# The last two odd token blocks of a MoE-and-attention kernel are finished by ScalarE and GpSimd instead of VectorE

**Trace summary.** One profiled execution on the slowest core, in us unless ns is written; L12 is line 12 of the kernel. 1 busy time (PEld: TensorE's weight loads), 2 busy tenths in 40 slices (PEclk: granted clock), 3 DMA queues, 4 the chain that ended last, 5 costly groups with the idle time before them and its releaser, 6 DMA issues.

```text
span 520.2 us, 10686 instructions
## 1 busy us (share of the span) xinstructions
PE 503.9 (97%) x3329; PEld 452.3 (87%) x3329; DVE 349.2 (67%) x922; ACT 276.6 (53%) x815; POOL 279.8 (54%) x371
## 2 busy tenths in 40 slices
PE   8899999999899999999999999999999999999994
PEld 4687999987798998999998989989988788899984
DVE  5788766589465675865846847758548668766646
ACT  3984566614462663646636636546455465466540
POOL 1896777741862571651744716716532243677750
PEclk9999999999999999999999999999999999999999
DMA  8961333252001001010010010010001230233336
GB/s 278 372 202 44 108 104 103 102 173 71 14 8 60 1 23 60 20 59 1 20 60 0 20 60 2 18 60 20 0 2 40 82 123 0 80 105 102 102 122 205
DMA packets 20128, 39.41 MB, mean 76 GB/s; under 512 B 2944, under 2 KB 10496, under 8 KB 20096
## 3 DMA queue, kind: packets, MB, share of 16 engines
q1 hardware_dynamic: 15680, 26.92, 15.5%
q0 software_dynamic: 4416, 12.06, 7.2%
HBM read 29.80 MB, written 9.18 MB: 75 GB/s over the span
## 4 chain that ended last, share of the span: by engine, by line
PE 83%; DVE 7%; DMA 4%; issue 2%; POOL 1%; SPq 1%; ACT 1%; POOLq 0%; DVEq 0%
PE bank L183 20%; PE bank L185 19%; PE bank L184 19%; PE bank L1708 5%; PE bank L1720 4%; PE bank L1707 3%; PE bank L1749 3%; PE bank L1144 2%; DVE x_res L975 2%; DMA xn<-y_by_token 2%; DMA wgu_r<-in_wgu 1%; PE bank L189 1%; PE bank L1747 1%; PE bank L190 1%; DVE xn L237 1%
## 5 line engine op out<-in xcount | busy, mean ns | idle before, releaser
L1452 POOL TENSOR_TENSOR s_a<-s_a,rr_a 128x128 f32<-128x128 f32 x64 | 25.8, 403 | 133.3 <-DVE rr_a L1569 132.5
L1502 ACT ACTIVATE s_a<-s_a,mn_a 128x128 f32<-128x128 f32 (+1 forms) x128 | 57.1, 458 | 18.6 <-DVE mn_a L1563 18.3
L183 PE MATMUL bank<-xT_h,area_h 128*128 128x512 f32 x124 | 51.3, 414 | 0.0
L1495 ACT ACTIVATE qk_a<-bank,bias_a 128x512 f32<-128x512 f32 x32 | 22.1, 690 | 51.2 <-PE bank L185 48.5
L185 PE MATMUL bank<-xT_h,area_l 128*128 128x512 f32 x124 | 48.6, 392 | 0.0
L184 PE MATMUL bank<-xT_l,area_h 128*128 128x512 f32 x124 | 48.5, 391 | 0.0
L571 POOL DMA_INDIRECT xn<-x_normed,tok_i_f x38 | 37.2, 980 | 20.2 <-issue 9.7
L1517 ACT ACTIVATE area_h<-bank,bias_a 128x256 fp32r<-128x256 f32 x64 | 29.1, 480 | 29.3 <-PE bank L1749 28.6
L1551 DVE TENSOR_SCALAR qk_a<-bank,bias_a 128x512 f32<-128x512 f32 x32 | 24.0, 750 | 29.9 <-PE bank L185 29.9
L1563 DVE TENSOR_REDUCE mn_a<-s_a 128x1 f32<-128x128 f32 (+1 forms) x128 | 39.2, 347 | 2.2
L1559 DVE SCALAR_TENSOR_TENSOR s_a<-bank,cst 128x384 f32<-128x384 f32 x64 | 35.2, 549 | 8.1 <-PE bank L1708 8.0
(11 more groups left out here) (210 smaller groups left out, 1713.5 us busy)
## 6 DMA issues: line engine op xcount, KB each, us to landing
area<-in_wqkv SPq DMA_DIRECT2D x8, 768.0 KB, 4.1
area_r<-in_w SPq DMA_DIRECT2D x16, 256.0 KB, 4.0
w_r<-in_w SPq DMA_DIRECT2D x8, 352.0 KB, 7.6
x_normed<-xn SPq DMA_DIRECT2D x4, 512.0 KB, 4.7
area<-in_wo SPq DMA_DIRECT2D x8, 256.0 KB, 2.6
xn<-y_by_token SPq DMA_DIRECT2D x8, 256.0 KB, 3.8
x_res<-in_x_in SPq DMA_DIRECT2D x4, 256.0 KB, 4.5
wgu_r<-in_wgu SPq DMA_DIRECT2D x4, 256.0 KB, 7.6
```

The source lines that it names most:

```text
L183: pe.matmul(psum, lhs[0], rhs[0], start=first, stop=False)
L1502: act.activation(s[b][:, cols], s[b][:, cols], ACT.Exp, bias=mn[:, b, t:t + 1], scale=-1.0, accum_out=rs[:, b, t:t + 1]).then_inc(s_e, 1)
```

**Starting point.**

| | before |
|---|---|
| device time, median of 3 (lowest to highest) | 521.42 us (521.23 to 522.05) |
| the profiled execution's own time / its span | 522.0 us / 520.2 us |
| granted TensorE clock, mean | 0.998 of full speed |
| busy share of the span: PE, VectorE (DVE), ScalarE (ACT), GpSimd (POOL) | 97%, 67%, 53%, 54% |

**Task.**

```python
g, u = jnp.split(x @ shared_gate_up_w.T, 2, axis=-1)
shared = jax.nn.silu(g) * u @ shared_down_w.T
shared = jax.nn.sigmoid(x @ shared_gate_w.T) * shared
...
ye = jnp.einsum('tei,ehi->teh', he, w2)
out = jnp.einsum('teh,te->th', ye, combine.astype(x.dtype)) + shared
...
x = x + 0.5 * _L0_ffn_ref(_layernorm(x, axis=-1), ...)   # first
x = x + _L0_attn_ref(_layernorm(x, axis=-1), ...)
x = x + 0.5 * _L0_ffn_ref(_layernorm(x, axis=-1), ...)   # second; its result is the output
```

**Modification.** In the second feed-forward layer blocks 5 and 7 (`alone`) are no longer VectorE's. ScalarE scales the shared expert's row out of PSUM into `hs` and the two expert rows in place; GpSimd adds the three to `x_res`, one after the other; ScalarE issues the two stores. VectorE keeps blocks 0 to 4 and 6 (`paired`), with the shared term of block 4 added between the expert terms of the first blocks and that of block 6 before the expert terms of 4 and 6. SyncE loads the rows in the order 0, 1, 2, 3, 5, 7, 4, 6 and stores the six paired blocks, each of which now waits for its own last term and no longer for that of its pair. The first layer is as before.

```diff
--- before.py
+++ after.py
@@ -379,6 +379,10 @@
                 s_ye = sem(f"s_ye_{tag}")
                 s_add = s_adds[tag]
                 s_out = None if first else sem("s_out")
+                alone = [] if after else [NT // 2 + 1, NT - 1]
+                paired = [j for j in range(NT) if j not in alone]
+                s_scaled = sem("s_scaled") if alone else None
+                s_lone = sem("s_lone") if alone else None
 
 
                 def ring_uses(m, depth):
@@ -478,7 +482,7 @@
 
                 def pair_added(j):
 
-                    return 2 * TOP_K * (j // 2 + 1)
+                    return 2 * TOP_K * (paired.index(j) // 2 + 1)
 
                 def attention_high(act, t):
 
@@ -535,14 +539,13 @@
 
                     for b in range(YR):
                         sp.wait_ge(s_yst[b], 16 * ring_uses(b + (NM - 1 - b) // YR * YR, YR) + 16)
-                    for j in range(NT):
+                    for j in range(NT) if after else (*range(NT // 2), *alone, *paired[NT // 2:]):
                         sp.dma_start(y_buf(j), yd[VOID * P:, :].rearrange("(t j p) d -> j p t d", t=TOP_K, p=P)[j]
                                      ).then_inc(s_y[Y_BUF[j]], 16)
                     if not first:
-                        for j in range(NT):
-
-                            sp.wait_ge(s_add, pair_added(j))
-                            sp.wait_ge(s_dnv, j + 1)
+                        for j in paired:
+                            sp.wait_ge(s_add, pair_added(j) - 1 + paired.index(j) % 2)
+                            sp.wait_ge(s_dnv, paired.index(j) + 1)
                             sp.dma_start(out[:, j, :], x_res[:, j, :]).then_inc(s_out, 16)
                         sp.wait_ge(s_out, 16 * NT)
 
@@ -588,6 +591,13 @@
                             attention_low(pool, t)
                         for pair in range(2):
                             norm_rstd(pool, after, 0, pair)
+
+                    for at, j in enumerate(alone):
+                        for k, part in enumerate((hs[at][:, 0:D], y_buf(j)[:, 0, :], y_buf(j)[:, 1, :])):
+                            pool.wait_ge(s_scaled, 3 * at + k + 1)
+                            if k:
+                                pool.wait_ge(s_lone, 3 * at + k)
+                            pool.tensor_tensor(x_res[:, j, :], x_res[:, j, :], part, ALU.add).then_inc(s_lone, 1)
 
                 def run_act(act):
                     def highs(place):
@@ -713,6 +723,18 @@
                         shared_high(c)
                     if after:
                         norm_high(act, after, 0, (4, 5))
+
+                    for at, j in enumerate(alone):
+                        act.wait_ge(s_dn, sums(j))
+                        act.activation(hs[at][:, 0:D], out_bank(j), ACT.Identity,
+                                       scale=gates_r[:, 1, j:j + 1]).then_inc(s_scaled, 1)
+                        act.wait_ge(s_y[Y_BUF[j]], y_count(j))
+                        for t, w in enumerate((gates_r[:, 0, j:j + 1], cw2[:, j:j + 1])):
+                            act.activation(y_buf(j)[:, t, :], y_buf(j)[:, t, :], ACT.Identity,
+                                           scale=w).then_inc(s_scaled, 1)
+                    for at, j in enumerate(alone):
+                        act.wait_ge(s_lone, 3 * (at + 1))
+                        act.dma_start(out[:, j, :], x_res[:, j, :]).then_inc(s_out, 16)
 
                 def run_dve(dve):
                     steps = [0]
@@ -965,12 +987,12 @@
                     def add(h):
 
                         a, t = divmod(h, TOP_K)
-                        for j in (2 * a, 2 * a + 1):
+                        for j in paired[2 * a:2 * a + 2]:
                             if t == 0:
                                 dve.wait_ge(s_y[Y_BUF[j]], y_count(j))
                             else:
 
-                                dve.wait_ge(s_add, pair_added(j) - 4 + j % 2 + 1)
+                                dve.wait_ge(s_add, pair_added(j) - 4 + paired.index(j) % 2 + 1)
                             w = gates_r[:, 0, j:j + 1] if t == 0 else cw2[:, j:j + 1]
                             dve.scalar_tensor_tensor(x_res[:, j, :], y_buf(j)[:, t, :], w, x_res[:, j, :],
                                                      ALU.mult, ALU.add).then_inc(s_add, 1)
@@ -982,6 +1004,8 @@
                         shared_low(c)
                     for h in range(NT // 2):
                         add(h)
+                        if h == 1 and not after:
+                            shared_out(paired[NT // 2])
                         if after and h % 2:
 
                             dve.wait_ge(s_add, TOP_K * (h + 1))
@@ -990,14 +1014,17 @@
                             norm_aggr(dve, after, 0, h // 2)
                     if after:
                         norm_apply(dve, after, 0, 0)
-                    for j in (NT // 2, NT // 2 + 1):
-                        shared_out(j)
                     if after:
+                        for j in (NT // 2, NT // 2 + 1):
+                            shared_out(j)
                         norm_apply(dve, after, 0, 1)
+                    else:
+                        shared_out(paired[-1])
                     dve.wait_ge(s_dnv, NT // 2 + 2)
                     add(NT // 2)
                     add(NT // 2 + 1)
-                    add(NT - 2)
+                    if after:
+                        add(NT - 2)
 
                     def last_outs():
                         dve.wait_ge(s_add, TOP_K * NT)
@@ -1007,9 +1034,6 @@
                     if after:
                         norm_low(dve, after, 0, (4, 5))
                         later["adds"], later["outs"] = (lambda: add(NT - 1)), last_outs
-                    else:
-                        add(NT - 1)
-                        last_outs()
 
                 def run_pe(pe):
                     if first:
```

**After the run.** Run time went up by 0.67%.

| | before | changed |
|---|---|---|
| device time, median of 10 | 521.81 us | 525.45 us |
| lowest to highest | 520.86 to 522.91 us | 524.12 to 526.36 us |
| the profiled execution's span | 520.2 us | 523.7 us |

The ratio is 1.0067 (95% interval 1.0054 to 1.0080): the changed kernel is slower by about 3.5 us. The forecast was 1.2 us faster.

What follows compares the result with a forecast made beforehand. VectorE's chain and one store were taken to set the end; 0.95 us from earlier issue and 0.25 us from faster landing gave 1.2 us, from 521.4 to 520.2 us, 8 times in 10 between 519.1 and 521.6 us.

Steps and rivals of the forecast that it cites:

- VectorE's chain and one store set the end: Last 13 us: VectorE works until 516.4 us, the last store is issued at 516.5 us and lands 3.3 us later.
- 515.5 us: End of block 7's new chain: 513.05 + 0.4 + 3 x 0.68 us, with its store issued at 515.55 us.
- landing 0.25 us faster: Last store's landing at the kernel's end: it travels more alone, which saves a further 0.25 us.
- The step on the issue: Last store, block 7's, at the kernel's end: issued at 515.55 us instead of 516.5 us, 0.95 us saved.
- Three of 0.62 us with short hand-overs: Block 7's chain: three dependent GpSimd additions of 0.62 us, with 0.05 to 0.1 us for each hand-over.
- VectorE was to end near 514.8 us: VectorE's end: six operations fewer; last loads land near 513.4 us, then about three operations follow.
- The feared side: Stores issued by ScalarE: if its first start or land about 2 us later than SyncE's, the kernel takes 522.5 us.

**Why the prediction was wrong.**

**The main cause.** The slowdown is the wait of the final barrier for GpSimd's drain: at the end of the program each engine has an instruction DRAIN, and then all engines meet at a barrier. GpSimd's drain ended 7.6 us after its last instruction in all six profiles, whatever that instruction was:

| kernel | GpSimd's last instruction | it ends, us | its drain ends, us | between, us |
|---|---|---|---|---|
| before | scatter | 502.75 | 510.34 | 7.6 |
| changed | addition, 128 x 256 | 515.88 | 523.5 | 7.6 |
| before + a small operation at the very end | addition, 128 x 2 | 516.66 | 524.25 | 7.6 |
| before + the same, 2.4 us earlier | addition, 128 x 2 | 514.43 | 522.03 | 7.6 |
| changed, all stores issued by SyncE | addition, 128 x 256 | 515.31 | 522.9 | 7.6 |
| changed, six additions on VectorE | scatter | 502.47 | 510.06 | 7.6 |

The kernel before hid it behind VectorE and the stores. The change put GpSimd's last addition at 515.9 us; the stores had landed at 518.2 us, and the engines then stood at the barrier for 5.3 us. One 0.19 us operation on GpSimd, added at the end of the kernel before, cost 4.3 us. With the six additions taken from GpSimd and given to VectorE, and all else of the change kept, the kernel took 520.47 us, about 2 us less than the kernel before beside it, where the changed kernel had taken 3.5 us more.

**"VectorE's chain and one store set the end" was the step that failed.** It was true of the kernel before, but it was used for the changed kernel with GpSimd added as one more chain of arithmetic that ends at its store. In these six profiles the end came when both the last store had landed and the last of the engines' drains was over. The 7.6 us behind GpSimd's last instruction were no term of the sum, though the trace of before holds them: a drain of 10.5 us on GpSimd's queue, starting at 499.8 us, off the path by 9.5 us. With that term, 515.5 us (where the forecast had GpSimd's last addition end) + 7.6 gives 523.1 us for the drain's end, against the 519.8 us of the stores before, about 3.3 us slower, close to the 3.5 us of the measured ratio.

**The data were in memory sooner, but not for the reason given.** The forecast had the last store issued 0.95 us sooner than before and landing 0.25 us faster, 1.2 us in all. In the profiles all data were in memory at 519.8 us before and at 518.2 us in the changed kernel, 1.6 us sooner. Only 0.3 us of it is the earlier issue (516.2 us instead of 516.5 us); 1.3 us is the landing, 2.0 us instead of 3.3 us. The step on the issue was wrong, and that the size came out near was luck. The barrier hid all of it.

The last store was also not that of block 7, which ScalarE issued at 515.9 us, but that of block 6, the last of VectorE's, at 516.2 us. (A single profile has the last matmul at its own time: 513.0 us before, 512.2 us changed. The end did not follow it. With only the small operation added to the kernel before, the last matmul ended at 511.6 us, or at 511.9 us with the operation earlier, and the data were in memory at 519.8 us in both, as before.)

**The additions on GpSimd were sized too small.** Three of 0.62 us with short hand-overs were to bring block 7 to its store 2.55 us after the last matmul. It took 3.7 us, so block 7's store was issued at 515.9 us instead of 515.55 us, though the last matmul was 0.8 us earlier than the forecast counted with. The additions took 0.72 to 0.91 us, started up to 1.05 us apart, and block 7's first also waited until GpSimd was done with block 5.

**VectorE slowed down beside GpSimd, which was not foreseen.** VectorE was to end near 514.8 us and ended at 516.15 us. Its fused operation with both inputs in SBUF took 0.94 to 0.95 us while GpSimd added, 0.48 us before, and 0.48 us again with the additions taken off GpSimd. The one that reads PSUM ran at 0.47 us in the changed kernel, at 511.55 us, partly beside an addition of GpSimd's. One operation of the kernel before, with both inputs in SBUF:

```profile
510.15 0.48 DVE L975 SCALAR_TENSOR_TENSOR x_res<-xn,gates_r_f,x_res 128x256 f32<-128x256 f32 x1 [0.39 <-DMA xn<-y_by_token]
```

The Trainium skill, "SBUF — State Buffer", section "Who interferes with whom", says that a VectorE instruction with two SBUF inputs contends with a GpSimd instruction that reads SBUF, and one with at most one such input, outside the 2-port perf modes, does not. The trace of the changed kernel agrees in both. With all stores issued by SyncE one operation with both inputs in SBUF began 0.13 us ahead of a GpSimd addition and was not slowed: it took 0.49 us, and the addition 0.94 us. The slowdown took from the gain of the offload, but is not why the kernel is slower: VectorE still ended at 516.15 us, earlier than before.

**The feared side was the wrong one.** A slow first use of ScalarE's queue was named as the strongest way to a slower kernel. ScalarE's two stores landed in 2.2 and 2.0 us, the last like SyncE's, and the changed kernel with all stores issued by SyncE still took 525.13 us.

**What to carry to other kernels.**

Before work is put on an engine that had been done early, look in the trace at its drain at the end of the program: how long it takes behind the engine's last instruction, and how much of it is hidden now. Work may move to that engine without cost only as far as its last instruction plus that drain stays ahead of the last store's landing. In the kernel before GpSimd's last instruction had to end by about 519.8 - 7.6 = 512.2 us, an estimate from the traces; a small operation that ended at 514.4 us made it 1.5 us longer, one that ended at 516.7 us 4.3 us. Where a change brings the last store forward, the limit moves forward too. When a span ends with microseconds in which nothing computes and no data move, list every engine's instructions on the line of the final barrier, and do not rely on the one name that the waits give.

**What the runs showed of the hardware that was not expected.**

- GpSimd's drain at the end of the program ended 7.6 us after its last instruction in all six profiles, after a scatter as after an addition of 0.19 us. VectorE's, in the kernel before, ended within 0.1 us of its last operation (drain from 515.55 us for 0.91 us, last operation until 516.41 us). Not every drain on GpSimd takes that long: the one at the start of the kernel before (L1868, where the program is set up), ahead of any indirect transfer, took 0.17 us and ended within 0.1 us of the last instruction ahead of the barrier. All six kernels had issued indirect transfers from GpSimd by the end; whether a kernel without them has so long a drain there was not tried, and what the 7.6 us are spent on is open.

```profile
L1868 POOLq DRAIN  x1: 171/171/171, 0.3 to 0.3; - x1
```

- VectorE's multiply and add of 128 x 256 with both inputs in SBUF took 0.48 us alone and 0.94 to 0.95 us beside GpSimd's additions in the changed kernel (0.49 to 0.98 us with all stores issued by SyncE). The additions themselves took 0.72 to 0.94 us.
- Of stores of 128 KB at the end, alike in size and shape, the last took 3.3 us to land in the kernel before and 3.2 to 3.3 us with a small GpSimd operation added to it, but 2.0 us in the changed kernel, 2.0 us in the changed kernel with all stores issued by SyncE, and 2.1 us with the additions on VectorE. A second queue is thus not needed for the faster landing; what sets it is open.
